# A graph network kernel: region sums and source rows put into one program per engine

## The diff under test

`source_rows` as a block of its own is gone. Each engine's program of `region_sums_and_source_rows` goes on from the region sums into the source rows with no block end between. The 17 steps that followed the last block are no longer a loop of their own: their norm steps stand one by one ahead of the work on the first half blocks. SyncE stores the first half of `key_rows` after it has asked for region block 60, and loads the keys of the first three blocks, into buffers beyond the region ring, after region block 70. The second half of `key_rows` is stored after the last region block, and the load that first needs it waits for it. TensorE's half blocks wait for the low part of the chunk that they read (`l_`). One of the five row buffers moves from `work` to `tmp_space`, and the semaphores are divided otherwise between the stages.

```diff
-        def region_sums():
+        def region_sums_and_source_rows():
...
-            AFTER = 17
...
+            rows_sem = stage_sems(0)
+            key_at = [R * ring_size + u * (CAP // 2) for u in range(3)] + [u * (CAP // 2) for u in range(KB - 3)]
...
+            FIRST_KEYS, FIRST_STORED = NB - 28, NB - 38
...
 # SyncE
+                        if b == FIRST_STORED:
+                            store_keys(0)
+                        if b == FIRST_KEYS:
+                            e.wait_ge(kx, 1)
+                            e.wait_ge(kw, 16)
+                            for k in range(3):
+                                load_keys(k)
+                    e.wait_ge(mm, NB)
+                    e.wait_ge(kd, NB)
+                    for b in range(3, KB):
+                        load_keys(b)
+                    store_keys(1)
+                    for b in range(NB):
+                        if b + KB < NB:
+                            if (b + KB) * CAPT < halves[0][2] * P < (b + KB + 1) * CAPT + CAPT:
+                                e.wait_ge(kw, 32)
+                            e.wait_ge(s_oh, 2 * b + 2)
+                            load_keys(b + KB)
...
 # ScalarE
-                    for b in range(NB, NB + AFTER):
+                    e.wait_ge(kx, 1)
+                    e.wait_ge(kc, NB)
+                    for n in range(NU):
+                        b = NB + n
                         for k, (at_, c0, c1) in enumerate(halves):
                             if b == at_ + 2:
                                 keys_across(k, c0, c1)
                         in_step(b, chunks, norms)
+                        high_rows(n)
+                        if n:
+                            middle_rows(n - 1)
+                    middle_rows(NU - 1)
...
 # TensorE
+                    e.wait_ge(ad, NB)
+                    for n in range(NU):
+                        if n % 2 == 0 and n // 2 in [c.start for c in chunks]:
+                            e.wait_ge(l_, chunk_of(n // 2) + 1)
+                        if n == NP - 1:
+                            e.wait_ge(ke, 2)
+                        e.wait_ge(s_oh, n + 1)
...
 # VectorE
-                    for b in range(NB, NB + AFTER):
-                        in_step(b, chunks, norms)
+                    select(0)
+                    select(1)
+                    for n in range(NU):
+                        in_step(NB + n, chunks, norms)
+                        multiply(n)
+                        if n:
+                            rest_of_rows(n - 1)
+                        if n + 2 < NU:
+                            select(n + 2)
+                    rest_of_rows(NU - 1)
...
 # GpSimd
-                    for b in range(NB, NB + AFTER):
-                        in_step(b, chunks, norms)
+                    e.wait_ge(mm, NB)
+                    e.wait_ge(kd, NB)
+                    for rows in rows_b:
+                        e.memset(rows[:, :, 3 * D + 1], 0.0).then_inc(z_, 1)
+                    for n in range(NU):
+                        in_step(NB + n, chunks, norms)
+                        low_rows(n)
...
-        source_rows()
```

More of the change, by code:

```diff
@@ L121, in program, with stage_sems @@
         banks = [[], []]
-        met = sem("met")
-        def stage_sems(bank):
-            taken = iter(range(256))
+        met = [sem(f"met{k}") for k in range(2)]
+        def stage_sems(bank, first=0):
+            taken = iter(range(first, 256))
             def take(name):
@@ L137, in clear_stage @@
                 e.sem_clear(s)
-            if bank == 1:
-                e.sem_clear(met)
         def cleared(bank):
@@ L1474, in in_turn @@
                         stage(now - k)
+        ROW_SEMS = 20
         def in_step(now, parts, stages):
@@ L1535, in region_sums @@
             n_starts = n_counts + 12
+            rows_sem = stage_sems(0)
+            KB, OB, FLAT = 5, 5, 3
+            U, NU = CAPT // 2, 2 * NB
+            size = CAPT * SW // 2
+            key_at = [R * ring_size + u * (CAP // 2) for u in range(3)] + [u * (CAP // 2) for u in range(KB - 3)]
+            key_bc = [tmp_space[:, a:a + CAP // 2].bitcast(BF16) for a in key_at]
+            which_at = (KB - 3) * (CAP // 2)
+            which = [tmp_space[:, which_at + u * (U * P // 2):which_at + (u + 1) * (U * P // 2)].bitcast(BF16) for u in range(2)]
+            last_at, left_at = which_at + U * P, key_at[2] + CAP // 2
+            assert last_at + size <= R * ring_size and left_at + U * D <= tmp_space.shape[1] and size <= NB * EXTRA
+            rows_d = [*(spaces[0][:, u * size:(u + 1) * size] for u in range(FLAT)), work[:, 0:size],
+                      tmp_space[:, last_at:last_at + size]]
+            rows_d = [a.bitcast(BF16) for a in rows_d]
+            rows_b = [a.rearrange("p (t w) -> p t w", w=SW) for a in rows_d]
+            left = [spaces[0][:, FLAT * size:FLAT * size + U * D], spaces[0][:, FLAT * size + U * D:FLAT * size + 2 * U * D],
+                    tmp_space[:, left_at:left_at + U * D]]
+            left = [a.rearrange("p (t d) -> p t d", d=D) for a in left]
+            ps_rows = [a[:, 0:U * D].rearrange("p (t d) -> p t d", d=D) for a in (ps_th, ps_fx, ps_rc, ps_ag)]
+            NP = len(ps_rows)
+            kl, st = [rows_sem(f"g_kl{u}") for u in range(KB)], [rows_sem(f"g_st{u}") for u in range(OB)]
+            s_oh, s_mm, m, hw, r1, mw, lw, dw, z_ = (rows_sem(f"g_{k}") for k in ("oh", "mm", "m", "hw", "r1", "mw", "lw", "dw", "z"))
+            assert KB + OB + 9 <= ROW_SEMS
+            half_of = lambda n: slice((n % 2) * U, (n % 2 + 1) * U)
+            chunk_of = lambda b: next(k for k, c in enumerate(chunks) if b < c.stop)
+            FIRST_KEYS, FIRST_STORED = NB - 28, NB - 38
+            assert halves[0][0] + 2 < FIRST_STORED - R
             with Bodies() as block:
@@ L1541, in _, with store_keys, load_keys @@
                 def _(e):
+                    def store_keys(k):
+                        _, c0, c1 = halves[k]
+                        e.wait_ge(ke, k + 1)
+                        e.dma_start(key_rows.rearrange("(c t) p -> t c p", t=P)[:, c0:c1, :], across[:, c0:c1, :]).then_inc(kw, 16)
+                    def load_keys(b):
+                        e.dma_start(key_bc[b % KB], key_rows[b * CAPT:(b + 1) * CAPT, :].rearrange("(o t) p -> o (t p)", o=1)
+                                    .broadcast_to([P, CAP])).then_inc(kl[b % KB], 16)
                     for b in range(NB):
@@ L1548, in _ @@
                                         "(p t) w -> p (t w)", p=P)).then_inc(ld[b % R], 16)
[L1549 to L1552, removed]
+                        if b == FIRST_STORED:
[16 more added lines that the diff above has]
+                            load_keys(b + KB)
+                        e.wait_ge(lw, 2 * b + 2)
+                        e.wait_ge(dw, b + 1)
+                        n = early_tiles(b)
+                        for t0, t1 in ((0, n), (n, CAPT)):
+                            e.dma_start(run_rows[b * CAP + t0 * P:b * CAP + t1 * P, :].rearrange("(p t) w -> p (t w)", p=P),
+                                        rows_d[b % OB][:, t0 * SW:t1 * SW]).then_inc(st[b % OB], 16)
+                    for u in range(OB):
+                        e.wait_ge(st[u], 32 * len(range(u, NB, OB)))
                 @block.scalar
@@ L1626, in _, with high_rows, middle_rows @@
                         in_step(b, chunks, norms)
-                    for b in range(NB, NB + AFTER):
+                    def high_rows(n):
+                        b = n // 2
+                        if n % 2 == 0:
+                            if b >= OB:
+                                e.wait_ge(st[b % OB], 32 * (b // OB))
+                            else:
+                                e.wait_ge(z_, b + 1)
+                            e.copy(rows_b[b % OB][:, :, 3 * D], keys[:, 1, b * CAPT:(b + 1) * CAPT]).then_inc(dw, 1)
+                        e.wait_ge(m, n + 1)
+                        e.copy(rows_b[b % OB][:, half_of(n), 0:D], ps_rows[n % NP]).then_inc(hw, 1)
+                    def middle_rows(n):
+                        e.wait_ge(r1, n + 1)
+                        e.copy(rows_b[n // 2 % OB][:, half_of(n), D:2 * D], left[n % 3]).then_inc(mw, 1)
+                    e.wait_ge(kx, 1)
+                    e.wait_ge(kc, NB)
+                    for n in range(NU):
+                        b = NB + n
                         for k, (at_, c0, c1) in enumerate(halves):
@@ L1670, in _ @@
                                 last.then_inc(kt, 1)
+                    e.wait_ge(ad, NB)
[5 more added lines that the diff above has]
+                        e.wait_ge(s_oh, n + 1)
+                        if n >= NP:
+                            e.wait_ge(r1, n - NP + 1)
+                        for t in range(U):
+                            for c in range(PARTS):
+                                last = e.matmul(ps_rows[n % NP][:, t, :], which[n % 2][:, t * P:(t + 1) * P],
```

(65 more changed lines are left out.)

## The program it belongs to

```python
# layer 0: continuous filter convolution
Wxh = x @ Wl.T + bl
h = silu(edge_attr @ Wf1.T + bf1)
msg = (h @ Wf2.T + bf2) * Wxh[dst]
y = x + segment_sum(msg, src)
x = layernorm(x + layernorm(y) * gamma + beta)
# layer 1: weighted sum over neighbours, then an MLP
agg = segment_sum(x[src] * edge_weight[:, None], dst)
out = layernorm(x + relu((agg + x) @ W1 + b1) @ W2 + b2)
```

## Where the time went without the edit

| what | before |
|---|---|
| median of three runs | 3252.3 us |
| profiled execution, its own time | 3243.08 us |
| span of that profile | 3241.4 us |
| VectorE busy | 2508.7 us, 77% of the span |
| GpSimd busy | 2242.6 us, 69% |
| TensorE busy (matmuls) | 2025.8 us, 62% |
| ScalarE busy | 1005.4 us, 31% |
| data moved by DMA | 605.83 MB, mean 187 GB/s |

### Its profile

One profiled execution on the slowest core, in us unless ns is written; L12 is line 12 of the kernel. 1 busy time (PEld: TensorE's weight loads), 2 busy tenths in 40 slices (PEclk: granted clock), 3 DMA queues, 4 the chain that ended last, 5 costly groups with the idle time before them and its releaser, 6 DMA issues. The chain is left out here.

```text
span 3241.4 us, 57000 instructions
## 1 busy us (share of the span) xinstructions
PE 2025.8 (62%) x18002; PEld 1346.5 (42%) x18002; DVE 2508.7 (77%) x4978; ACT 1005.4 (31%) x2287; POOL 2242.6 (69%) x2187
## 2 busy tenths in 40 slices
PE   4655555555555556666676666763783666648886
PEld 3222222222222233334343444443783555547776
DVE  7877777767777777778887788774875999968887
ACT  3222222222222222222222222221676776631001
POOL 2777777777777777777777777774232666658885
PEclk6888888888888788888888888886755877779999
DMA  8544444333333334444444445443653999989997
GB/s 243 164 126 125 126 126 152 96 96 96 96 95 94 91 121 131 126 138 139 141 144 145 136 147 149 148 122 113 199 173 110 384 396 381 384 332 401 393 403 293
DMA packets 237919, 605.83 MB, mean 187 GB/s; under 512 B 86223, under 2 KB 103503, under 8 KB 225079
## 3 DMA queue, kind: packets, MB, share of 16 engines
q1 hardware_dynamic: 163151, 385.88, 37.1%
q0 software_dynamic: 67488, 210.15, 17.5%
q10 hardware_dynamic: 7088, 7.31, 0.9%
HBM read 403.92 MB, written 199.25 MB: 186 GB/s over the span
## 5 line engine op out<-in xcount | busy, mean ns | idle before, releaser
L1420 POOL DMA_INDIRECT region_rows<-x_space,pos x1664 | 1639.4, 985 | 525.9 <-issue 522.2
L1216 PE MATMUL ps_rc<-ident,work 128*128 128x128 f32 x832 | 174.5, 347 | 758.9 <-DVE work L1316 758.9
L1123 ACT CAST x_space<-ps_rc 128x512 bf16<-128x512 f32 x208 | 121.7, 585 | 1451.9 <-PE ps_rc L1216 1451.9
L1216 PEld LDWEIGHTS ps_rc<-ident,work 128*128 128x128 f32 x832 | 113.6, 173 | 930.6 <-issue 930.6
L1305 DVE TENSOR_REDUCE rank<-work 128x8 f32<-128x784 f32 x208 | 323.4, 1555 | 21.4
L1209 PE MATMUL ps_fx<-work,w_wf 128*128 128x512 f32 x416 | 247.5, 678 | 60.2 <-ACT work L1114 58.5
L1321 DVE TENSOR_TENSOR work<-ps_rc,x_space 128x512 f32<-128x512 f32 x208 | 143.8, 692 | 117.8 <-ACT x_space L1123 117.8
L1202 PE MATMUL ps_fx<-work,x_space 128*64 128x512 bf16 x1248 | 225.5, 478 | 0.0
L1179 PE MATMUL ps_th<-x_space,w_wf 128*128 128x512 f32 x416 | 221.1, 615 | 0.0
L1301 DVE TENSOR_TENSOR work<-onehot,ps_rc 128x784 f32<-128x784 bf16 x208 | 202.0, 971 | 7.1
L1285 DVE COPY x_space<-edges_space 128x16 f32 (+1 forms) x208 | 41.1, 198 | 212.8 <-DMA region_rows<-x_space,pos 208.7
(11 more groups left out here) (309 smaller groups left out, 5213.1 us busy)
## 6 DMA issues: line engine op xcount, KB each, us to landing
tmp_space<-key_rows SPq DMA_DIRECT2D x98, 576.0 KB, 12.6
x_space<-rbf SPq DMA_DIRECT2D x104, 512.0 KB, 3.8
tmp_space<-rel_rows SPq DMA_DIRECT2D x104, 512.0 KB
region_rows<-x_space,pos POOLq DMA_INDIRECT x1664
tmp_space<-region_rows SPq DMA_DIRECT2D x48, 441.0 KB, 4.1
tmp_space<-region_rows SPq DMA_DIRECT2D x25, 588.0 KB, 5.0
region_rows<-x_space SPq DMA_DIRECT2D x12, 1176.0 KB, 6.8
tmp_space<-region_rows SPq DMA_DIRECT2D x25, 539.0 KB, 4.6
```

The lines of the kernel that those rows point to most:

```text
L1216: last = e.transpose(ps_cnt[:, t * P:(t + 1) * P], product[:, t * P:(t + 1) * P], ident[:, :])
L1420: e.indirect_dma_start(out=region_rows, out_offset=bass.IndirectOffsetOnAxis(ap=pos[j][:, t:t + 1], axis=0), in_=rows_f[j][:, t, :], in_of ...
```

## Expected

The prediction took the source rows as bound by DMA (share 1.02) and VectorE (333 of 350 us), leaving only the gap to win: 66 - 44 = 22 us, so 3230 us, with a range of 3218 to 3243 us.

## Measured

The edit saved 0.64% of the run time.

| what | before | after |
|---|---|---|
| median of five runs | 3244.86 us (3243.53 to 3255.75) | 3228.24 us (3224.57 to 3230.44) |
| ratio of the times, over all runs | | 0.9936, 95% interval 0.9923 to 0.9950 |
| profiled execution, its own time | 3243.08 us | 3230.44 us |
| span of that profile | 3241.4 us | 3228.6 us |
| VectorE busy, whole span | 2508.7 us | 2510.7 us |

By the ratio the kernel is faster by 0.64%, 20.8 us of 3245, with an interval of 16 to 25 us; the two medians lie 16.6 us apart, within that interval. With two more runs the median of the kernel before is 3244.86 us, where the median of three was 3252.3 us. VectorE's and ScalarE's work and the traffic stay the same within 0.5%; the gain is idle time.

The account below looks back on a forecast made before the run.

Parts of the forecast that it names:

- The gap of 33.3 us between the last sum and the first select is all there is to win: Between last region sum and first source-row select: only these 33.3 us can be won; the steady pace of 1.92 us stays.
- The sum of 22 us: Gap and 17 half blocks: 66 us before, 44 us when they share the time with the norms, so 22 us won.
- the longest work of one engine as the price of the mix, 44 us: Norms among 17 half blocks: VectorE needs 31.1 + 9.2 = 40.3 us, ScalarE 23.1 + 20.7 = 43.8 us.
- No wait above 1 us at the sharpest handovers.: Norm steps between engines: lags mostly leave a step of slack; no wait above 1 us, offset by unused pipeline start-up time.
- The way to the other side: Norm waits hold up half blocks: 17 steps of 4.5 us, 76.5 against 66 us, about 3263 us; slower by over 0.3%: 0.03.
- The early keys cost the sums nothing.: Key loads during the region sums: about 1.8 MB more in a stage whose ring is five blocks deep, counted as nothing.

## Looking back

### Why the prediction was right, and where its sum was off

**The main cause.** The gain is the idle gap between the region sums with their norms and the source rows, which are worked off in half blocks of nine tiles. Take the stretch from VectorE's last region sum to the start of GpSimd's subtraction for the 18th half block, the first behind the 17 norm steps. It took 70.3 us, of which VectorE was idle for 27.0 us; after the change it takes 53.0 us with 3.0 us idle. With the norms put back ahead of the half blocks, but the programs still joined and the first keys still loaded early, it took 59.2 us. So about 11.1 us come from the block end that is gone and the first key load that is hidden, and 6.2 us from laying the norms among the half blocks. With only the first keys loaded late it took 56.3 us, so the early keys are worth 3.3 us of the stretch where the rest stays. The totals have the same order, with overlapping intervals: ratios of 0.9936 for the whole change, 0.9953 with late keys and 0.9962 with the norms ahead.

**The gap of 33.3 us between the last sum and the first select is all there is to win, since the source rows keep their pace.** Right. The steady part ran at 1.93 us for a half block before and 1.94 us after, with the DMA engines at a share of 1.01 to 1.02.

**The sum of 22 us.** It was predicted as 66 us before against 44 us after for the gap and 17 half blocks. In the stretch that can be compared, that is 70.3 against 48.3 us, and 53.0 us were measured: 17.3 us won instead of 22. The timed ratio gives 20.8 us, with an interval of 16 to 25 us, which holds both. That the time itself came within 2 us of the 3230 us predicted (3228.24 us) is luck in part: 3230 was 22 us below a median of 3252.3 us, and over five runs the kernel before has 3244.86 us. From there 22 us less would have been 3222.9 us; the medians moved by 16.6 us.

**The step that failed: the longest work of one engine as the price of the mix, 44 us.** The prediction added each engine's work for the half blocks and for the norms, found 43.8 us for ScalarE and 31.1 + 9.2 = 40.3 us for VectorE, and took ScalarE's as the limit. In the changed kernel ScalarE was busy for 41.4 of the 53.0 us, VectorE for 50.0 us: the limit was VectorE, and its term was too small. The two parts of that term were read where they ran apart: the half blocks in the steady part, the norms in the gap. In the kernel before they came to 43.3 us over the compared stretch (it holds the first selects and a few operations of the next half blocks too); mixed, the same 82 operations took 50.0 us. The selects went to 0.76 us in the mean, against 0.57 us with GpSimd's subtractions made cheap, and the last two norm subtractions to 1.27 and 1.38 us, against 0.40 and 0.35 us. With the subtractions on GpSimd made cheap VectorE needed 43.4 us. So 6.5 us were lost where VectorE's operations stood beside a busy GpSimd. A select of 1.49 us started 0.06 us after a GpSimd subtraction and ended 0.3 us behind it, and the two norm subtractions ended 0.2 to 0.3 us behind theirs. VectorE's operations with an input in PSUM took 0.73 to 0.77 us beside GpSimd and without, and a reduction of 128x256 took 0.39 us beside a GpSimd subtraction and 0.41 us without. By the Trainium skill, page "SBUF — State Buffer", section "SBUF: two separate sides", VectorE and GpSimd share one pair of SBUF ports, which is held for a whole instruction while the other engine blocks, by a GpSimd operation or by a VectorE operation that is in a two-port mode or has two SBUF inputs (these only against a GpSimd operation that reads SBUF). The trace agrees, with the ends just named and with the operations that stayed at their length.

**"No wait above 1 us at the sharpest handovers."** Missed in size: in the changed kernel VectorE's longest wait for ScalarE is 1.6 us, and ScalarE's longest for VectorE 2.1 us, behind a prolonged VectorE operation (total, times, longest).

```profile
DVE stat L1800 <- ACT stat L1456: 1.6, 1, 1.6
...
ACT x_space L1694 <- DVE ps_ag L1926: 2.5, 2, 2.1
```

VectorE's waits weighed more when GpSimd's subtractions were cheap: the stretch fell by 3.7 us to 49.3 us, while VectorE's idle time rose from 3.0 to 5.9 us. That is 1 us from the 48.3 us of the prediction: 3.7 of the 4.7 us that it was short are the collisions with GpSimd.

**The way to the other side, 4.5 us for each of the 17 steps, if each norm wait held up a half block.** It did not come: from the first to the 18th subtraction there were 2522.77 - 2477.56 = 45.2 us, 2.66 us for each step.

**The early keys cost the sums nothing.** Not refuted: with them the last sum started at 2469.8 us, with late keys at 2469.2 us, and the changed kernel's own profiles differ by more (2469.8 and 2473.6 us).

**The rest of the way.** The two profiled executions differ by 12.6 us, less than the 17.3 us won in the stretch: from the 18th subtraction to VectorE's first operation of the next stage there were 351.8 us before and 354.8 us after, and 364.1 us in a second profile of the changed kernel. These lengths follow VectorE's waits for the DMA loads of keys that its selects need, which came to 16.9, 22.1 and 30.6 us there. Without these waits the part took 332.7 to 334.9 us in all seven profiles, those of the runs that were changed for a test among them. So part of what is won ahead of the source rows can be lost again while they wait for their loads. Whether these waits grew because of the change stays open: they differ more between two profiles of the same kernel than between before and after.

### What to carry to other kernels

When two stages are laid into each other, price the mix by an account of each engine, busy and idle, and not by the length of the gap; and don't add busy times that were read where the two stages ran apart. Here an operation that was blocked by another engine showed in the trace as a longer operation, not as idle time: VectorE was 94% busy over the stretch of 53.0 us, with 6.5 us of that lost beside GpSimd, so compare the mean of an operation with its shortest. Ask of each VectorE operation on SBUF what GpSimd will be doing beside it, and see in the trace which kinds lengthen: selects and subtractions of two SBUF tensors did here, reductions and operations with an input in PSUM did not.

### What the runs showed of the hardware that was not expected

Collisions between VectorE and GpSimd depended on phase. In the steady source rows GpSimd is busy for 63% of the time, yet the selects (one-hots of 128x1152 elements) took 0.53 us in the mean after the change and none over 0.66 us: they lie between GpSimd's subtractions or start shortly before the end of one. Before the change the mean was 0.55 us, but three selects that had waited 0.8 to 0.9 us for their keys, and so started out of step, took 1.41 to 1.55 us. Among the norms' irregular steps the same select took up to 1.49 us, and an operation on 128x3 elements 0.87 us instead of 0.17 us.

The DMA rate of the source rows differed between groups of runs. The changed kernel moved 382 GB/s in its first profile and 372 GB/s in its second, with the DMA share at 1.01 and 1.02:

```profile
2527.00:2870.00 343.00, 225.71 (x4624) 202.07 (x4620) 312.67 (x514) 230.39 (x429) 212.18 (x172) 0.73 1.02 372
```

That is 343 / 172 = 1.99 us for a half block. Over 300 us of the steady part, the three profiles taken on the chip of that second one moved 373 to 377 GB/s and the other four 383 to 389 GB/s; what makes the difference is not shown. The changed kernel's median moved by 13 us between the two groups (3228.24 and 3241.53 us) while the ratio to the kernel before stayed at 0.9936 and 0.9937: a gain of half a per cent can be read only against the old kernel on the same chip.
